# Graph attention on one core: adjacency bytes turned into the mask by DMA transposes instead of PE transposes

**Profile.** How to read it: one execution, slowest core, us unless ns; L and a number is a source line. 1 busy time by engine, 2 the same in 40 slices (tenths; PEclk the granted TensorE clock), 3 DMA queues, 4 the chain that set the end, 5 groups by cost and what they waited for, 6 DMA issues and landing times.

```text
span 685.1 us, 21228 instructions
## 1 busy us (share of the span) xinstructions
PE 576.9 (84%) x8675; PEld 561.5 (82%) x8675; DVE 614.0 (90%) x1014; ACT 562.3 (82%) x1016; POOL 80.8 (12%) x60
## 2 busy tenths in 40 slices
PE   3978236899979969996999789996999699997991
PEld 3856136899978969996999789996999699997991
DVE  3587799798897999999999999999999999999984
ACT  1466799677778996999699988998799889989862
POOL 2647587000000000000000000000000000000000
PEclk9988657899999989998999989998999899999996
DMA  7885322343444444544654445444554535101000
GB/s 262 220 287 149 130 61 63 113 143 105 138 136 146 146 139 149 170 140 126 187 160 126 149 133 162 141 134 148 178 162 124 157 115 183 67 11 57 9 2 32
DMA packets 51789, 90.11 MB, mean 132 GB/s; under 512 B 2000, under 2 KB 14800, under 8 KB 51696
## 3 DMA queue, kind: packets, MB, share of 16 engines
q1 hardware_dynamic: 47472, 84.48, 40.2%
q10 hardware_dynamic: 4224, 4.19, 1.7%
HBM read 84.41 MB, written 4.26 MB: 129 GB/s over the span
## 4 chain that ended last, share of the span: by engine, by line
issue 84%; DVE 7%; PE 3%; DMA 3%; POOL 1%; ACT 1%; SPq 0%; POOLq 0%; DVEq 0%
DVE store_parts L777 3%; PE acc L405 2%; DMA adj_in<-in_adj 2%; POOL store_parts L320 1%; DMA bits<-in_x 1%; DVE bits L627 1%; DVE adj_by L586 1%; PE tb L379 1%; DVE wmax L728 1%; DVE mask L709 0%; ACT y L484 0%; DVE mask L597 0%; ACT y L512 0%; SPq L215 0%; PE acc L388 0%
## 5 line engine op out<-in xcount | busy, mean ns | idle before, releaser
L366 PE MATMUL acc<-store_parts,bits 128*128 128x130 f16 x8192 | 502.7, 224 | 40.6 <-issue 25.3
L366 PEld LDWEIGHTS acc<-store_parts,bits 128*128 128x128 fp8e4 x8192 | 495.5, 99 | 45.0 <-issue 44.2
L454 ACT ACTIVATE sgn<-slb,slr 128x512 int8<-128x512 f32 x698 | 443.2, 724 | 10.2 <-DVE bits L630 6.4
L627 DVE SCALAR_TENSOR_TENSOR bits<-sgn,mask 128x1024 uint32<-128x1024 uint32 x128 | 158.1, 1235 | 19.9 <-ACT sgn L454 13.4
L614 DVE TENSOR_SCALAR sgn<-slb,nsr 128x512 uint8<-128x512 f32 x262 | 113.9, 480 | 0.3
L586 DVE TENSOR_SCALAR adj_by<-adj_in 128x2048 fp8e4<-128x2048 int32 x64 | 90.2, 1410 | 6.5 <-DMA adj_in<-in_adj 6.5
L630 DVE TENSOR_SCALAR bits<-bits 128x1024 uint32<-128x1024 uint32 x128 | 91.0, 711 | 4.4
L469 ACT ACTIVATE scratch<-acc,cn 128x130 f32<-128x130 f32 x128 | 46.7, 367 | 38.2 <-PE acc L366 38.2
L304 POOL TENSOR_TENSOR rstd<-var,half 128x4 f32<-128x4 f32 x8 | 9.2, 1156 | 552.5 <-DVE var L683 552.5
L340 PE MATMUL tb<-ident,adj_by 128*128 128x128 f32 x224 | 36.9, 291 | 29.9 <-issue 23.7
L340 PEld LDWEIGHTS tb<-ident,adj_by 128*128 128x128 f32 x224 | 25.5, 150 | 30.9 <-issue 30.9
(11 more groups left out here) (72 smaller groups left out, 202.2 us busy)
## 6 DMA issues: line engine op xcount, KB each, us to landing
adj_in<-in_adj SPq DMA_DIRECT2D x64, 1024.0 KB, 6.1
slb<-sl_rows SPq DMA_DIRECT2D x32, 256.0 KB, 6.4
bits<-in_x SPq DMA_DIRECT2D x8, 512.0 KB, 9.9
xin<-in_x SPq DMA_DIRECT2D x8, 512.0 KB, 3.5
out<-y ACTq DMA_DIRECT2D x8, 512.0 KB, 4.8
wext<-in_L_gnn_W SPq DMA_DIRECT2D x1, 256.0 KB, 2.8
mask<-in_L_gnn_a_l SPq DMA_DIRECT2D x1, 128.0 KB, 4.5
mask<-in_L_gnn_a_r SPq DMA_DIRECT2D x1, 128.0 KB, 6.1
```

What stands on the lines that cost most here:

```text
L366: last = nc.tensor.matmul(acc[:, bank, col:col + PW], by[i][:, q, b, s, :], parts[:, QB * k + q, b, h, i, :], start=first, stop=final, ski ...
L454: last = nc.scalar.activation(to[:, q, b, :], slb[:, h, :], ACT.Sign, bias=slr[:, QB * k + q, b, H + h:H + h + 1])
L627: nc.vector.scalar_tensor_tensor(out=pairs[k][1], in0=sgn[:, k, :], scalar=FLIP, in1=m, op0=ALU.bitwise_xor, op1=ALU.bitwise_and).then_inc ...
```

**Timings so far.**

| | before |
|---|---|
| median of 3 runs | 686.31 us (686.22 to 686.87) |
| the profiled execution's own time | 686.94 us |
| its span in the profile | 685.1 us |
| busy: VectorE (DVE) | 614.0 us, 90% |
| busy: TensorE (PE) | 576.9 us, 84% |
| busy: ScalarE (ACT) | 562.3 us, 82% |
| queue 1, where SyncE's DMAs run | 84.48 MB, 40.2% of 16 engines' span |

**Reference program.**

```python
# x: (4096, 256) f32, adj: (4096, 4096) int32 of 0 and 1, W: (256, 256), a_l and a_r: (4, 64)
mask = A + jnp.eye(n, dtype=A.dtype) > 0
Wh = (H @ W).reshape(n, N_HEADS, D_K)
sl = jnp.einsum('nhd,hd->nh', Wh, a_l)
sr = jnp.einsum('nhd,hd->nh', Wh, a_r)
e = jax.nn.leaky_relu(sl[:, :, None] + sr.T[None, :, :], negative_slope=0.2)
e = jnp.where(mask[:, None, :], e, -jnp.inf)
alpha = jnp.nan_to_num(jax.nn.softmax(e, axis=2), nan=0.0)
out = jnp.einsum('nhm,mhd->nhd', alpha, Wh).reshape(n, OUT_DIM)
x = _layernorm(x + jax.nn.elu(out), axis=-1)
```

**Change tried.** The PE transposes of the mask blocks and the copies out of PSUM are gone. VectorE's cast now writes bytes with the value 0xA0 or 0, with the bytes of two adjacent rows side by side in a 2-byte element. SyncE then issues two DMA transposes for each block, SBUF to SBUF, each of 128 x 512 elements of 2 bytes (128 KB); they interleave so that a 32-bit word of the mask again holds four rows. The load of a block becomes two DMAs of 512 KB, with the rows split to suit. VectorE waits for landed transposes where it waited for TensorE (before a cast, before `add_own`, before a quarter's mask is used). The split of the compares between ScalarE and VectorE is as before.

```diff
--- before.py
+++ after.py
...
@@ -52,8 +52,7 @@
     BIT = 0x20
     MARK = -0x60
     BYTES = 0x01010101
-    FLIP, EITHER = 0x80 * BYTES, 0xA0 * BYTES
-    EDGE_CODE = 0.9375
+    FLIP, EITHER = 0x80 * BYTES, 0xA0
     WIDE = 2.0 ** 13
     WIDE1 = 2.0 ** 14
     TINY = 1e-30
@@ -166,7 +165,9 @@
         drop_ready, far_ready, factors_ready = sem("drop_ready"), sem("far_ready"), sem("factors_ready")
         carg_ready, cn_ready = sem("carg_ready"), sem("cn_ready")
         head_act, head_pool, parts_ready = sem("head_act"), sem("head_pool"), sem("parts_ready")
-        own_ready, bytes_ready, mask_turned, mask_ready = sem("own_ready"), sem("bytes_ready"), sem("mask_turned"), sem("mask_ready")
+        own_ready, bytes_ready = sem("own_ready"), sem("bytes_ready")
+        mask_landed = [sem(f"mask_landed{i}") for i in range(2)]
+        mask_free = sem("mask_free")
         own_added = sem("own_added")
         cmp_act, cmp_dve, pair_ready, quarter_done = sem("cmp_act"), sem("cmp_dve"), sem("pair_ready"), sem("quarter_done")
         quarter_begun, signs_ready = sem("quarter_begun"), sem("signs_ready")
@@ -205,7 +206,18 @@
                     src = adj.rearrange("(c r) m -> c r m", r=BLK)[c, :, q * BLK:(q + 1) * BLK]
                 if not isinstance(c, int) or NB * c + q >= 2:
                     sp.wait_ge(bytes_ready, NB * c + (q - 1))
-                sp.dma_start(adj_in[:, q % 2], src.rearrange("(p s) m -> p s m", s=SUB)).then_inc(adj_loaded[q % 2], 16)
+                rows_of = src.rearrange("(g p r) m -> g p r m", g=2, r=2)
+                for g in range(2):
+                    sp.dma_start(adj_in[:, q % 2, 2 * g:2 * g + 2], rows_of[g]).then_inc(adj_loaded[q % 2], 16)
+
+            def turn_mask(c, q):
+
+                sp.wait_ge(bytes_ready, NB * c + (q + 1))
+                sp.sem_inc(mask_free, 1)
+                by = adj_by[:, q % 2, :].bitcast(U16).rearrange("p (g m) -> p g m", g=2)
+                to = mask[:, c & 1, q, :].bitcast(U16).rearrange("p (b g n) -> p b g n", b=SUB, g=2)
+                for g in range(2):
+                    sp.dma_start_transpose(to[:, :, g, :], by[:, g, :]).then_inc(mask_landed[q % 2], 16)
 
             def load_sl(c, h):
                 if not isinstance(c, int) or c >= 1:
@@ -232,6 +244,7 @@
             load_x(3)
             for q in range(NB):
                 load_adj(*divmod(q + 2, NB))
+                turn_mask(0, q)
                 if q + 4 < NB:
                     load_x(q + 4)
                 sp.wait_ge(rows_copied, q + 1)
@@ -243,31 +256,47 @@
             for i in range(2):
                 sp.wait_ge(rows_stored[i], 16 * (NB // 2))
             load_res(0)
+            sp.wait_ge(wh_done, NB)
+            sp.sem_inc(mask_free, 1)
 
             def during(c, more):
 
                 first = isinstance(c, int) and c == 0
                 last = isinstance(c, int) and c == NB - 1
+                if not last and not first:
+                    sp.wait_ge(signs_ready, NQ * H * c)
+                    sp.sem_inc(mask_free, 1)
                 if not last:
                     load_adj(c + 1, 2)
+                    turn_mask(c + 1, 0)
                     load_adj(c + 1, 3)
+                    turn_mask(c + 1, 1)
                 if not first:
                     load_sl(c, 2)
                     load_sl(c, 3)
                 if not last:
                     load_adj(c + 1, 4)
+                    turn_mask(c + 1, 2)
                 if not first:
                     sp.wait_ge(sum_done, c)
                     load_res(c)
                 if not last:
                     load_adj(c + 1, 5)
+                    turn_mask(c + 1, 3)
                     load_sl(c + 1, 0)
                     load_adj(c + 1, 6)
+                    turn_mask(c + 1, 4)
                     load_adj(c + 1, 7)
+                    turn_mask(c + 1, 5)
                     load_sl(c + 1, 1)
                 if more:
                     load_adj(c + 2, 0)
+                if not last:
+                    turn_mask(c + 1, 6)
+                if more:
                     load_adj(c + 2, 1)
+                if not last:
+                    turn_mask(c + 1, 7)
 
             during(0, True)
             with sp.Fori(1, NB - 2) as c:
@@ -326,26 +355,10 @@
 
         @block.tensor
         def _(pe):
-            def turn_mask(c, q):
-
-                pe.wait_ge(bytes_ready, NB * c + (q + 1))
-                start = isinstance(c, int) and c == 0
-                if not start:
-                    pe.wait_ge(mask_ready, NB * c + (q - 1))
-                elif q >= 1:
-                    pe.wait_ge(mask_ready, q)
-                bank = rb[:, 1, :] if start else tb[:, q % 2, :]
-                by = adj_by[:, q % 2, :].bitcast(F32).rearrange("p (s w) -> p s w", s=SUB)
-                for s in range(SUB):
-                    last = nc.tensor.transpose(bank[:, s * P:(s + 1) * P], by[:, s, :], ident[:])
-                last.then_inc(mask_turned, 1)
-
-            def unit(c, h, prep):
+            def unit(c, h):
 
                 u = H * c + h
                 for k in range(NQ):
-                    if prep and k % 2 == 0:
-                        turn_mask(c + 1, (NQ * h + k) // 2)
                     pe.wait_ge(pair_ready, NQ * u + (k + 1))
                     if isinstance(c, int) and u == 0:
                         pe.wait_ge(parts_ready, QB * (k + 1))
@@ -405,12 +418,10 @@
                         last = nc.tensor.matmul(acc[:, s, 0:WX], xt[:, q % 2, kk, s * P:(s + 1) * P], wext[:, kk, :],
                                                 start=kk == 0, stop=kk == KT - 1)
                 last.then_inc(wh_done, 1)
-                turn_mask(0, q)
                 turn_rows(q)
 
             pe.wait_ge(peak_ready, 1)
             pe.wait_ge(rows_copied, NB)
-            pe.wait_ge(mask_ready, NB)
             nc.tensor.transpose(rb[0:H + 1, 1, 0:P], peak[:], ident[:]).then_inc(peak_turned, 1)
             pe.wait_ge(top_ready, 1)
             pe.wait_ge(consts_ready, 2)
@@ -418,12 +429,12 @@
             pe.wait_ge(wh_copied, NB)
             pe.wait_ge(smax_copied, 1)
             for h in range(H):
-                unit(0, h, True)
+                unit(0, h)
             with pe.Fori(1, NB - 1) as c:
                 for h in range(H):
-                    unit(c, h, True)
+                    unit(c, h)
             for h in range(H):
-                unit(NB - 1, h, False)
+                unit(NB - 1, h)
 
 
         @block.scalar
@@ -577,29 +588,24 @@
 
             def bytes_free(c, q):
 
-                dve.wait_ge(adj_loaded[q % 2], 16 * (4 * c + (q // 2 + 1)))
+                dve.wait_ge(adj_loaded[q % 2], 32 * (4 * c + (q // 2 + 1)))
                 if not isinstance(c, int) or NB * c + q >= 2:
-                    dve.wait_ge(mask_turned, NB * c + (q - 1))
+                    dve.wait_ge(mask_landed[q % 2], 32 * (4 * c + q // 2))
 
             def to_bytes(q):
 
-                nc.vector.tensor_scalar(adj_by[:, q % 2, :].bitcast(F8).rearrange("p (m s) -> p s m", s=SUB), adj_in[:, q % 2], 0.0,
-                                        EDGE_CODE, ALU.is_le, ALU.subtract, saturate=False).then_inc(bytes_ready, 1)
+                nc.vector.tensor_scalar(adj_by[:, q % 2, :].rearrange("p (g m r) -> p g r m", g=2, r=2),
+                                        adj_in[:, q % 2].rearrange("p (g r) m -> p g r m", g=2), 0.0, float(EITHER),
+                                        ALU.is_gt, ALU.mult).then_inc(bytes_ready, 1)
 
             def cast_adj(c, q):
                 bytes_free(c, q)
                 to_bytes(q)
 
-            def take_mask(c, q):
-
-                dve.wait_ge(mask_turned, NB * c + (q + 1))
-                bank = rb[:, 1, :] if isinstance(c, int) and c == 0 else tb[:, q % 2, :]
-                nc.vector.tensor_scalar(mask[:, c & 1, q, :], bank.bitcast(U32), EITHER, None,
-                                        ALU.bitwise_and).then_inc(mask_ready, 1)
-
             def add_own(c):
 
-                dve.wait_ge(mask_ready, NB * c + (c + 1))
+                dve.wait_ge(mask_landed[0], 32 * (4 * c + (c // 2 + 1 if isinstance(c, int) else 4)))
+                dve.wait_ge(mask_landed[1], 32 * (4 * c + ((c + 1) // 2 if isinstance(c, int) else 3)))
                 diagonal = mask[:, c & 1, c, :]
                 nc.vector.tensor_tensor(diagonal, diagonal, own[:].rearrange("p s n -> p (s n)"), ALU.bitwise_or).then_inc(own_added, 1)
                 dve.wait_ge(own_added, c + 1)
@@ -620,7 +626,8 @@
                 g = NQ * (H * c + h) + k
                 dve.wait_ge(cmp_act, g + 1)
                 dve.wait_ge(cmp_dve, g + 1)
-                dve.wait_ge(mask_ready, NB * c + QB * (k + 1))
+                for landed in mask_landed:
+                    dve.wait_ge(landed, 32 * (4 * c + (k + 1)))
                 if not isinstance(c, int) or g >= NQ:
                     dve.wait_ge(quarter_done, g - (NQ - 1))
```

(11 more changed lines are left out.)

**Predicted.** VectorE was taken to set the pace before, ScalarE after (64.5 us plus 3 friction, about 68 per stage). Six stages gaining 24 us and the head 2 gave 660; late transposes made it 665 us, range 652 to 730.

**Effect.** The kernel now needs 3.2% less time.

The kernel after takes 665.15 us (median of 4 runs, 663.11 to 666.06), the kernel before 686.59 us beside it. The ratio is 0.9682, with a 95% interval of 0.9658 to 0.9706, so 3.2% faster, where 665 us were forecast. The profiled execution took 663.11 us, its span is 661.3 us.

What follows compares the result with a forecast made beforehand.

Steps and rivals of the forecast that it cites:

- VectorE sets the pace, TensorE's transposes are off the path: Steady stages before: VectorE busy about 69 of 72.1 us; the change takes 5.5 us from it and 5.3 from TensorE.
- ScalarE becomes the fullest, a stage takes 68 us with the same friction: Steady stages after: ScalarE 64.5 us busy, VectorE 63.5, TensorE 59.5; with 3 us friction about 68, 4 less.
- The cast stays at 1.41 us: VectorE's cast of mask blocks: unchanged at 1.41 us, with same elements, same source and still one-byte strided writes.
- Six stages gain 4 us, the head 2, late transposes take 5 back: Whole kernel: six full stages gain 24 us, head section 2, last stage nothing: 660; late transposes behind loads make it 665.
- The strongest danger is the DMA: 16 transposes fit only under 2.2 us each: DMA engines, each stage: share already 0.50, 16 transposes added; at 2.5 us each about 710 us, at 3.2 near 775.

**Why the time was forecast right, and what in the sum was wrong.**

**The main cause.** The kernel got 21.4 us faster (686.6 to 665.2, where 665 were forecast), and 14.7 of these hang on one thing: the mask's transposes left TensorE's queue, and at the same time the copies out of PSUM left VectorE's. Over five steady stages the kernel got 17.2 us shorter (356.1 to 338.9), TensorE's busy time fell by just that (326.3 to 309.1), and its idle time stayed at 29.8 us. With TensorE's transposes put back alone the kernel took 676.3 us instead of 665.2, with VectorE's copies alone 674.5, with both 679.8, of 686.4 for the kernel before. So each costs 9 to 11 us where the other is gone, and the two together 14.7 of the 21.4 us. Seen from the kernel with both, taking out the copies alone gives 3.5 us (679.8 to 676.3, with intervals that overlap), taking out the transposes alone 5.3 (to 674.5), and both 14.7: more than the two one by one. In the kernels with one of them put back it did not wait for the other, so these steps are a little rough.

**"VectorE sets the pace, TensorE's transposes are off the path": wrong.** The forecast took the fullest engine, VectorE with 57.5 of 60 us, as the one that sets a stage, and let TensorE's relief of 5.3 us per stage count for nothing. That work cost 11.1 us in the whole kernel when put back alone. TensorE was busy only 54.3 of 60 us, but its idle time was one hole of 6 us in a stage, a stop at the jump back of its loop, and 1 us besides: a queue that is full except for one hole is as much on the path as one with small gaps all over. The size was off as well: matmuls start again 0.44 us after the transposes of a block start, 3.5 us per stage for 8 blocks and not 5.3 (the transposes' busy time overlaps the matmuls').

**"ScalarE becomes the fullest, a stage takes 68 us with the same friction": right in size, wrong as a mechanism.** A stage took 67.8 us, and ScalarE was busy 57.3 of 60. But with two compares per stage moved from ScalarE to VectorE the steady stage stayed at 67.8 us. That kernel was 5.9 us faster (659.2), but not there: its trace is 3.0 us shorter than that of the kernel after, 2.0 of them in the head section and stages 0 and 1, where VectorE's waits for ScalarE fell from 7.7 to 2.7 us, and 1.0 at the end; the other 2.9 are not placed. In the steady part the three engines are level. With the copies gone and the transposes still there (676.3 us) the others waited for TensorE, ScalarE 17.6 us in five stages; with the transposes gone and the copies still there (674.5 us) TensorE waited for VectorE's bits. That the forecast hit 68 is in part luck: ScalarE's busy time plus 3 us comes to the same as TensorE's work plus its idle time, about 61.8 us busy and 6.0 us idle per stage.

**"The cast stays at 1.41 us": wrong, without effect.** It took 1.27 us. With the output bytes 4 apart again it took 1.43 us, and the kernel 663.6, no more than before.

**"Six stages gain 4 us, the head 2, late transposes take 5 back": the terms differ, the sum holds.** One instruction of GpSimd comes once a stage and serves as a mark. In the two profiled executions the first mark, which ends stage 0 while stage 1 runs, came 5.1 us earlier (195.40 to 190.35). The next six intervals gave 2.4, 4.0, 4.1, 3.3, 3.5 and 2.4 us, 19.7 in all and not 24, and the last lost 0.9. That makes the 23.8 us by which the spans differ; the medians differ by 21.4. Forecast were 24 + 2 - 5 = 21, measured in the traces 19.7 + 5.1 - 0.9: six stages gained less and the start more, and that the errors cancelled is luck. The projection loop of the head gained only 0.7 us (the start of the `peak` reduction, 72.73 to 72.03), since its fourth cast waited 8.7 us for a transpose that had not landed; in the kernel before that cast had waited 5.1 us for its load. All casts of the head together waited 10.5 us for transposes, where they had waited 6.5 us for loads. The other 4.4 us of the start lie between this loop and the first mark, mostly in stage 0, in which the mask of stage 1 is made: a cast at 112.1 us came at 110.9, only 1.2 us earlier. In the steady stages of the kernel after no wait for a transpose stands among the waits.

**"The strongest danger is the DMA: 16 transposes fit only under 2.2 us each": the danger did not come, and the limit was wrongly drawn.** The 2.2 us were worked out for a stage of 72 us; for the 68 us of the same forecast it would have been 2.0. The share of the DMA engines' time went from 0.48 to 0.77 of a stage in the stretch of 260 to 550 us. The estimate from these is (0.77 x 67.8 - 0.48 x 71.2) / 16 = 1.1 us of all engines for each. It holds also what the loads changed, which are two DMAs of 512 KB each now. With every transpose issued twice the share read 1.13, and a stage still took 67.9 us; by the same working the second 16 took 1.5 us each. So in the steady part the share is no capacity that ends at 1, and a price per transpose must not be set against what is missing to 1. What the doubled transposes cost, 4.8 us, lay in the head section, where casts waited 22.2 us for transposes instead of 10.5; there the share was 1.03 between 30 and 60 us already in the kernel after. The Trainium skill, in "Advanced Engine Details and Errata", section "X-Bar Transpose (TRN2)", says that transposing DMAs are as fast as ordinary ones. This trace does not agree for these sizes: by the estimate, 128 KB in 1.1 us of engine time is 116 GB/s, whereas the DMAs before, at 147 GB/s with a share of 0.48, moved 306 GB/s of busy time.

**What stays open.** With both pieces of work put back some 6.6 us of the gain remain. They lie in the steady stages, five of which take 349.4 us instead of 356.1. TensorE's busy time is then that of the kernel before, but each hole at the jump back is 4.6 us instead of 6.0 (18.4 against 24.0 us over four of them). With the cast in its old form too the ratio moved only from 0.9896 to 0.9920, inside the intervals, and the holes stayed at 4.6 us. In the kernel before the transposes read the cast bytes, in these runs a constant, and one of the four holes before ended with a wait for the cast. Whether that makes the holes longer was not tried, nor was the load of a block put back as one DMA of 1 MB.

**What to carry to other kernels.**

Look at how idle time is spread before calling an engine free: add up an engine's busy time and its single large hole, and compare that with the fullest engine. Where two or three engines are level, moving work off one buys little (3.5 or 5.3 us here); a change that relieves two of them at once, by giving the work to something with room (here the DMA engines), buys more than the two steps one by one (14.7 us here). A hole at a loop's jump back can be removed by writing the loop out (8.2 us here), but check first who uses the hole to catch up.

**What the runs showed of the hardware beyond that.**

- TensorE stood still for 4.7 to 5.5 us at each jump back of a loop with 1024 matmuls in its body (5.7 to 6.3 us in the kernel before, with 32 transposes in the body too); with the loop written out these stops were gone.
- Over the 3.9 us behind such a stop TensorE's granted clock was 0.50 to 0.51 in the kernel before and 0.56 to 0.63 in the kernel after, and 1.00 in the 5 us behind that in both (the stops that end at 396.3 and at 381.1 us).
- A DMA transpose of 128 x 512 elements of 2 bytes, SBUF to SBUF, landed 4.7 us after its issue in the median (2.4 to 9.5), and SyncE needed 1.24 us to issue one. The 128 of them brought the packets under 512 bytes from 2,000 to 72,656, some 550 for each. The Trainium skill, "DMA: Bandwidth & Descriptors", section "Latency and other measured facts", gives an effective 261 GB/s for a transposing DMA with a middle dimension that is not contiguous; the estimate above of 116 GB/s, with small packets beside loads of 512 KB, is less than half of it.
- VectorE's cast of 128 x 2048 int32 to bytes takes 1.27 us with the output bytes 2 apart and 1.43 us with them 4 apart, all else the same.
- The profile's DMA share stood above 1 (1.13 over 290 us), with no loss of time against the 67.8 us of a stage at 0.77.
